# Graph attention on one core: TensorE's side work in pieces behind the value blocks instead of whole rounds

### What is the reference?

```python
feats   = einsum('bnf,hfo->bhno', h, kernel)
f_self  = einsum('bnf,hfd->hbnd', h, attention_kernel)
f_other = einsum('bnf,hfd->hbdn', h, attention_kernel_2)
a_h = a[None]
masked = a_h * einsum('hbnd,hbdm->hbnm', f_self, f_other)
masked = where(masked >= 0, masked, 0.2 * masked) / sqrt(16)
masked = masked + where(a_h == 0, -1e9, 0)
attn = softmax(masked, axis=-1) * where(a_h == 0, 0, 1)
node = relu(einsum('bhnm,bhmo->bhno', transpose(attn, (1, 0, 2, 3)), feats) + bias)
x = layernorm(x + node.transpose(0, 2, 1, 3).reshape(-1, N, 64))
```

### What does the change do?

Slots are numbered through a batch: 72, one behind each block of value matmuls (two per group). A round is issued in pieces, one per slot: one transpose of the features, 128 columns of a projection, two value-row matmuls, two transposes of an out round. The norm rounds stay whole. `PREP_SLOTS` gives the slots of each round, `OUT_SLOTS` those of an out round in each strip. ScalarE and VectorE empty `misc` behind unit `2 * (last slot)` (norms: one unit later). The strip's closing steps (`NUMER_AT`, `SUMS_AT`, `FINISH_AT`, `Y_AT`, `CENTER_AT`, `ROOT_AT`) and GpSimd's splits (`SPLITS_AT`) move to later units; the splits move from the first strip's last groups and the second's first into the second strip.

```diff
--- before.py
+++ after.py
@@ -81,25 +81,27 @@
 
 
 ORDER = (("s", 0), ("l", 0), ("s", 1), ("l", 1), ("v", 0), ("s", 2), ("l", 2), ("s", 3), ("l", 3), ("v", 1))
-PREP_AT = [4, 8, 28, 32, 36, 40, 44, 76, 84]
-PREP_LAG = 3
-OUT_AT = 12
-NUMER_AT = 5
-SUMS_AT = 9
-FINISH_AT = (None, 16, 18, 34, 44)
+PREP_SLOTS = ((1, 2, 3), (6, 7, 8), (15, 16, 17, 18), (21, 22, 23, 24), (27, 28, 29, 30),
+              (39, 40), (43,), (46,), (50,))
+SLOTS = 2 * NT
+TAKE_AT = [2 * slots[-1] for slots in PREP_SLOTS]
+OUT_SLOTS = (11, 12)
+NUMER_AT = 6
+SUMS_AT = 2 * OUT_SLOTS[-1]
+FINISH_AT = (None, 27, 29, 38, 46)
 Y_STEPS = 4
-Y_AT = {5: (0, 1), 6: (2, 3)}
-ROOT_AT = 47
+Y_AT = {7: range(4)}
+ROOT_AT = 49
 
 MASKS_AT = ({0: 0, 1: 1, 2: 2, 3: 3}, {3: 0, 4: 1, 5: 2, 6: 3}, {1: 0, 2: 1, 3: 2, 4: 3})
-SPLITS_AT = ({10: (0, 1), 11: (2,)}, {0: (3,), 1: (4,), 2: (5,)}, {})
+SPLITS_AT = ({}, {5: (0, 1), 6: (2,), 8: (3,), 9: (4,), 11: (5,)}, {})
 REFINE_AT = {5: range(0, 4), 6: range(4, 8), 7: range(8, 12)}
 SCALE_AT = 7
-CENTER_AT = 9
+CENTER_AT = 10
 ROOT_EVERY = 1
 
-_USES = [n for _, n in sorted([(v, n) for n, v in enumerate(PREP_AT)]
-                              + [(SV * k + OUT_AT, -1 - k) for k in range(NS)])]
+_USES = [n for _, n in sorted([(slots[0], n) for n, slots in enumerate(PREP_SLOTS)]
+                              + [(SLOTS * k + OUT_SLOTS[0], -1 - k) for k in range(NS)])]
 PREP_PLACE = [1 + _USES.index(k) for k in range(PREP_ROUNDS)]
 OUT_PLACE = [1 + _USES.index(-1 - k) for k in range(NS)]
 OUT_PLACE_LAST = [1, 2, 3]
@@ -516,24 +518,35 @@
                     m = nc.tensor.transpose(misc[:, 0:P], norm[:, :], ident[:, :])
                 m.then_inc(misc_full, 1)
 
-            def prep_round(buf, r, n):
+            def prep_piece(buf, r, k, n):
                 if r >= VALS_ROUNDS:
                     norms_round(r - VALS_ROUNDS, n)
                     return
-                pe.wait_ge(misc_free, n)
+                if k == 0:
+                    pe.wait_ge(misc_free, n)
                 if r < XT_ROUNDS:
-                    m = turn_x(misc, buf, r)
+                    j = 6 * r + 2 * k
+                    m = nc.tensor.transpose(misc[:, k * P:(k + 1) * P],
+                                            x_sb[buf][:, j:j + 2, :].rearrange("p j f -> p (j f)"), ident[:, :])
                 elif r < PROJ_ROUNDS:
-                    m = project(misc, r - XT_ROUNDS)
-                else:
-                    m = value_rows(misc, r - PROJ_ROUNDS)
-                m.then_inc(misc_full, 1)
-
-            def out_round(n):
-                pe.wait_ge(misc_free, n)
-                for j in range(SJ):
+                    t, c = [(t, c + i * P) for t0, t1, c in PROJ_TILES[r - XT_ROUNDS]
+                            for i, t in enumerate(range(t0, t1, 2))][k]
+                    m = nc.tensor.matmul(misc[:, c:c + P], w_proj[:, t % 2, :], xT[:, t // 2, :],
+                                         start=True, stop=True, skip_group_check=True)
+                else:
+                    for c in range(2 * k, 2 * k + 2):
+                        m = nc.tensor.matmul(misc[:, c * P:(c + 1) * P], xT[:, 4 * (r - PROJ_ROUNDS) + c, :],
+                                             w_val[:, :], start=True, stop=True, skip_group_check=True)
+                if k == len(PREP_SLOTS[r]) - 1:
+                    m.then_inc(misc_full, 1)
+
+            def out_piece(k, n):
+                if k == 0:
+                    pe.wait_ge(misc_free, n)
+                for j in range(2 * k, 2 * k + 2):
                     m = nc.tensor.transpose(misc[:, j * P:(j + 1) * P], o_sb[:, j * P:(j + 1) * P], ident[:, :])
-                m.then_inc(misc_full, 1)
+                if k == 1:
+                    m.then_inc(misc_full, 1)
 
             pe.sem_inc(misc_full, VALS_ROUNDS)
             pe.wait_ge(ident_ready, 1)
@@ -611,6 +624,18 @@
                 nc.tensor.transpose(z[:, 0, 0:P], row_max[:, :], ident[:, :]).then_inc(big_turned, 1)
                 pe.wait_ge(big_parts, at(b, PARTS, PARTS))
 
+            def misc_pieces(slot, b, first, last):
+                for r, slots in enumerate(PREP_SLOTS):
+                    if slot in slots and not last:
+                        if slot == PREP_SLOTS[0][0]:
+                            pe.wait_ge(x_in, at(b, 32, 64))
+                        prep_piece((b + 1) % XB, r, slots.index(slot), use(b, PREP_PLACE[r]))
+                k = slot // SLOTS
+                if slot % SLOTS in OUT_SLOTS and not (first and k == 0):
+                    if slot % SLOTS == OUT_SLOTS[0]:
+                        pe.wait_ge(numer_free, at(b, NS, k + 1))
+                    out_piece(OUT_SLOTS.index(slot % SLOTS), use(b, (OUT_PLACE_LAST if last else OUT_PLACE)[k]))
+
             def groups(b, par, first, last, large):
                 if large:
                     large_scores(b, par)
@@ -622,15 +647,6 @@
                     for op, i in ORDER:
                         v, g = n * UNITS + i, n - VALUES_LAG
                         if op == "s":
-                            if v in PREP_AT and not last:
-                                r = PREP_AT.index(v)
-                                if r == 0:
-                                    pe.wait_ge(x_in, at(b, 32, 64))
-                                prep_round((b + 1) % XB, r, use(b, PREP_PLACE[r]))
-                            if v % SV == OUT_AT and not (first and v == OUT_AT):
-                                k = v // SV
-                                pe.wait_ge(numer_free, at(b, NS, k + 1))
-                                out_round(use(b, (OUT_PLACE_LAST if last else OUT_PLACE)[k]))
                             score(v, b, par, large)
                         elif op == "l":
                             k = n * LIFTS + i - LIFT_LAG
@@ -640,6 +656,8 @@
                             values(g, b, par, i)
                         elif not first:
                             values(GB + g, b - 1, 1 - par, i)
+                        if op == "v":
+                            misc_pieces(2 * n + i, b, first, last)
                 for k in range(LB - LIFT_LAG, LB):
                     lift(k, b, par, large)
 
@@ -667,7 +685,8 @@
                 for half in range(2):
                     values(g, B - 1, 1, half)
             pe.wait_ge(numer_free, at(B, NS, 1))
-            out_round(use(B - 1, NS + 1))
+            for k in range(2):
+                out_piece(k, use(B - 1, NS + 1))
             pe.br("pe_done")
             batches(large_batch)
             nc.switch_bb("pe_done")
@@ -768,8 +787,8 @@
                         numer_out(b, st - 1)
                     if v % SV == SUMS_AT and not (first and st == 0):
                         sums_out(b, st, use(b, (OUT_PLACE_LAST if last else OUT_PLACE)[st]))
-                    if v + PREP_LAG in PREP_AT[:VALS_ROUNDS] and not last:
-                        n = PREP_AT.index(v + PREP_LAG)
+                    if v in TAKE_AT[:VALS_ROUNDS] and not last:
+                        n = TAKE_AT.index(v)
                         take(1 - par, n, use(b, PREP_PLACE[n]))
 
             batches(batch)
@@ -908,8 +927,8 @@
                     dve.sem_inc(big_parts, PARTS)
                 for v in range(VB):
                     relu_mask(v, b, par)
-                    if v - PREP_LAG in PREP_AT[VALS_ROUNDS:] and not last:
-                        n = PREP_AT.index(v - PREP_LAG)
+                    if v - 1 in TAKE_AT[VALS_ROUNDS:] and not last:
+                        n = TAKE_AT.index(v - 1)
                         norms(1 - par, n - VALS_ROUNDS, use(b, PREP_PLACE[n]), 3 * (b + 1))
                     k = v // SV
                     if v % SV in FINISH_AT and not (first and k == 0):
```

### Where does the old version spend its time?

The page is one execution under the profiler, slowest core; times in us unless marked ns, Lnnn a source line. Parts: engine busy times, 40 slices in busy tenths (PEclk is TensorE's granted clock), DMA queues, the critical chain, the costliest instruction groups (busy, mean ns, idle before and its releaser), DMA issues.

```text
span 854.0 us, 18749 instructions
## 1 busy us (share of the span) xinstructions
PE 765.0 (90%) x7260; PEld 244.5 (29%) x7260; DVE 736.6 (86%) x1337; ACT 668.9 (78%) x1293; POOL 312.6 (37%) x423
## 2 busy tenths in 40 slices
PE   4299998999999999999989999899999999999991
PEld 3023232322223223322323223232232322222230
DVE  2288998899988999889988899889998899999991
ACT  2288887878978888878878788787897888888881
POOL 3014522533615235144332353253361523522133
PEclk7599999999999999999999999999999999999996
DMA  9896697258883598555983569715877459753100
GB/s 249 220 254 112 205 248 196 53 94 231 218 210 73 153 179 209 177 112 195 181 187 117 111 201 262 202 54 92 233 220 208 77 133 180 220 165 56 15 20 20
DMA packets 195726, 135.39 MB, mean 159 GB/s; under 512 B 177488, under 2 KB 177488, under 8 KB 195632
## 3 DMA queue, kind: packets, MB, share of 16 engines
q1 hardware_dynamic: 192800, 131.65, 62.4%
q10 hardware_dynamic: 2832, 2.49, 1.5%
HBM read 87.79 MB, written 9.36 MB: 114 GB/s over the span
## 4 chain that ended last, share of the span: by engine, by line
PE 66%; DVE 23%; ACT 5%; issue 2%; DMA 2%; ACTq 1%; POOL 1%; POOLq 0%; DVEq 0%
PE z L560 30%; PE numer L592 29%; DVE z L855 19%; ACT probs L766 3%; PE misc L495 3%; PE misc L535 2%; PE misc L501 1%; ACT o_sb L725 1%; DMA w_val<-in_L_gnn_kernel 1%; PE misc L488 1%; DVE vs L880 1%; ACTq L228 1%; DVE nwt L882 1%; DMA other_st<-parts_dram 1%; PE z L495 1%
## 5 line engine op out<-in xcount | busy, mean ns | idle before, releaser
L855 DVE SCALAR_TENSOR_TENSOR z<-z,maskT 128x512 f32<-128x512 f32 (+1 forms) x1152 | 695.9, 674 | 81.4 <-PE z L560 80.9
L766 ACT ACTIVATE probs<-z 128x512 f32<-128x512 f32 (+1 forms) x1152 | 621.7, 592 | 150.6 <-PE z L560 136.2
L560 PE MATMUL z<-self_st,other_st 64*128 64x512 f16 (+1 forms) x2304 | 405.8, 382 | 34.7 <-DVE z L855 15.0
L592 PE MATMUL numer<-probs,vals 128*32 128x256 f32 (+1 forms) x4608 | 366.1, 390 | 23.4 <-ACT o_sb L725 23.4
L560 PEld LDWEIGHTS z<-self_st,other_st 64*128 64x128 f16 x2304 | 109.3, 93 | 354.4 <-ACT probs L766 213.3
L369 POOL TENSOR_SCALAR mask<-edges 128x1500 int16<-128x1500 f32 x96 | 138.6, 1444 | 41.2 <-DMA edges<-in_adj 34.2
L592 PEld LDWEIGHTS numer<-probs,vals 128*32 128x32 f32 x4608 | 92.0, 108 | 187.4 <-ACT probs L766 94.0
L403 POOL TENSOR_TENSOR sums<-sums,rden 128x256 f32<-128x256 f32 x24 | 14.9, 622 | 326.4 <-DVE rden L866 326.4
L422 POOL TENSOR_SCALAR mean<-mean 128x4 f32<-128x4 f32 x24 | 5.5, 227 | 126.7 <-DVE mean L869 126.7
L394 POOL TENSOR_TENSOR part<-proj,part 128x512 f16<-128x512 f32 x21 | 23.8, 1162 | 0.0
L495 PE MATMUL misc<-xT,w_proj 128*128 128x512 f32 (+1 forms) x56 | 23.7, 525 | 0.0
(11 more groups left out here) (64 smaller groups left out, 208.3 us busy)
## 6 DMA issues: line engine op xcount, KB each, us to landing
edges<-in_adj SPq DMA_DIRECT2D x88, 750.0 KB, 6.0
parts_dram<-part SPq DMA_DIRECT2D x14, 384.0 KB, 4.4
self_st<-parts_dram SPq DMA_DIRECT2D x56, 96.0 KB, 3.3
other_st<-parts_dram SPq DMA_DIRECT2D x56, 96.0 KB, 3.9
edges<-in_adj SPq DMA_DIRECT2D x8, 468.8 KB
x_sb<-in_x SPq DMA_DIRECT2D x8, 352.0 KB
out<-cent SPq DMA_DIRECT2D x8, 352.0 KB
maskT<-mask SPq DMA_TRANSPOSE x96, 4.2
```

Of the source, the lines that this page charges most:

```text
L560: return nc.tensor.matmul(z[:, v % BUFS, 0:WIDTH[st]], other_st[par][rows, h // RG, c * P:(c + 1) * P], self_st[par][rows, h // RG, st * W ...
L592: m = nc.tensor.matmul(numer[h * OW:(h + 1) * OW, cols], vals[par][:, c, h, :], probs[:, g % PROBS, h, cols], start=c == 0 and half == 0, ...
L766: nc.scalar.activation(slot, bank, ACT.Exp, scale=LOW).then_inc(expd, 1)
L855: nc.vector.scalar_tensor_tensor(bank, bank, FLOOR, maskT[(par + st) % 2][:, c, 0:WIDTH[st]], ALU.max, ALU.mult).then_inc(masked, 1)
```

### How long did it take before?

| | before |
|---|---|
| time, median of 3 (lowest to highest) | 855.62 us (855.41 to 859.92) |
| the profiled execution's own time, its span | 855.7 us, 854.0 us |
| TensorE matmuls busy | 765.0 us, 90% |
| VectorE busy | 736.6 us, 86% |
| ScalarE busy | 668.9 us, 78% |
| GpSimd busy | 312.6 us, 37% |
| mean granted TensorE clock | 0.964 |

### What was predicted before the run?

VectorE's masking was taken to set the pace, with TensorE close behind. Of 5.0 us to win per batch, 2.7 stay net, 19 us over seven batches, 17 us after ScalarE's bunched copies: 838 us, range 826 to 853.

### What happened to the run time?

The kernel now needs 3.2% more time.

The changed kernel takes 883.75 us (median of 4, 881.39 to 885.91) against 855.51 us (median of 4): a ratio of 1.032, interval 1.027 to 1.0365. It is slower by 28 us, where 838 us had been forecast.

The account below looks back on a forecast made before the run.

Parts of the forecast that it names:

- The other waits, at strip and batch ends, stay.: Waits outside the crowded rounds, where strips and batches end, were taken as unchanged, with no gain or loss counted.
- VectorE's share of them: VectorE's closing steps, now closer to their producers, were to cost about 0.5 us more per batch.
- The sum: Per batch 5.0 us to win, losses of which 1.8 us stay, about 0.5 us for closing steps: net 2.7 us.
- The price of a piece: A quarter projection at 0.28 us makes its block 1.39 us against 1.21; twelve lose 2.2 us per batch.
- merely spread matmul work: On TensorE, the change was said to remove no matmul work, only to spread it over blocks.
- the whole change win 17: Whole run: 19 us over seven batches with preparation, less a little for ScalarE's bunched copies, leaves 17 us won.
- What was to be won: Per batch 5.0 us: crowded rounds 3.0, three out rounds at 0.4, two rounds of feature transposes 0.8 (estimate).
- The rival for a slower time: Third strip's mask transposes, queued behind later splits, land 5 us late per batch: 35 us lost, about 873 us; slower 0.10.

### Why was the prediction wrong?

The main cause of the slowdown is the move of one ScalarE copy by one unit, which the prediction had not priced. At a strip's start TensorE may not begin the new strip's value blocks until ScalarE has copied the last strip's sums out of the only `numer` bank. `NUMER_AT`, the unit (one score matmul, masking and exponential) behind which the copy is made, went from 5 to 6, so one more exponential stands ahead of that copy on ScalarE, and TensorE, which works in order, holds back the score matmuls behind the value block meanwhile: its wait grew from 1.0 to 1.45 us per strip on average (23.4 and 33.3 us in 23). With this constant alone put back the changed kernel took 864.0 us instead of 883.75; with it alone changed the kernel before took 876.9 us instead of 856.2. Both ways that is 20 us of the 28. The preparation pieces cost 14 us more, and the other moved positions gave 5 us back.

- **"The other waits, at strip and batch ends, stay."** This sentence of the prediction is the step that failed. The change listed new values for all closing steps; they were read as moves of off-path work, with 0.5 us per batch for VectorE's share of them. That share was in fact small (VectorE's wait for the copied sums went from 4.0 to 5.3 us in the whole run), but the copy sits on the path that feeds VectorE. The sum had no term for it, though the chain was in the trace of the kernel before: TensorE idle 1.0 us at each strip, released by ScalarE's copy, 23.4 us in all. One exponential later made it 36.8 us there.
- **The price of a piece.** A quarter of a projection was put at 0.28 us, a quarter of the whole round. Alone between a value block and a score matmul it takes 0.42 us, so twelve of them take 5.0 us per batch against 3.2 us for three whole rounds of 1.06 us. Transposes went the same way: of the features 0.26 us alone and 0.48 us for three in a row, of the sums 0.37 us for a pair and 0.59 us for four. Nor did the change merely spread matmul work, as the prediction had it: a projection matmul of a whole round had 512 or 256 columns behind one load of weights, a piece has 128, and the 56 weight loads and matmuls of the projections became 168. With 0.1 us to spare per block (two maskings take 1.21 us, TensorE's work for them 1.11 us), the pieces lost more than the rounds they replaced. With the preparation rounds issued whole, each at the place of its last piece, and all else as changed, the kernel took 870.0 us: as pieces the rounds cost 14 us more, where the prediction had the whole change win 17. The Trainium skill, TensorE: Matmul & The Clock Gate, Step-by-step: what each phase is for, says that a stream of matmuls hides each one's drain behind the next while an isolated one cannot. The measured prices point the same way (0.42 against 1.06 / 4 = 0.27 us), but a piece here stands between other matmuls and is not isolated, and no run tells a drain from a weight load.
- **What was to be won.** That there was time to win in strip 1 holds: it took 36.6 us with preparation and 30.8 us in the eighth batch, which has none. But the work that moved into strip 2 costs there what it spared in strip 1: with the copy put back and the pieces kept, strip 1 took 35.0 us instead of 36.6, strip 2 35.4 instead of 33.2, strip 3 31.2 instead of 30.9 (medians of the batches with preparation). With whole rounds merely spaced further apart, and the copy put back, strip 1 took 33.4 us instead of 36.6 and strip 2 34.9 instead of 33.2.
- **The rival for a slower time** was late mask transposes, because GpSimd's splits moved behind unit 60. No wait of VectorE for them appears in the trace; the kernel was slower for other reasons.
- **What hid part of the loss.** With the copy, the preparation rounds and the out rounds all as before, and only the positions left changed, the kernel took 851.4 us, 4.8 us less than before. Two small steps of the layer norm's root on VectorE, 1.1 and 1.0 us each beside GpSimd's mask making, took 0.16 us each at their new place; over the run they fell from 13.5 to 3.4 us. How much of the 4.8 us is theirs no run shows. While its batches ran the trace of that kernel also has the granted clock at its lower level for 30.7 us, where the kernel before has 17.1; by the price given below the difference takes back about 6 us, as an estimate.

Of the 20 us, 13.4 us are the wait itself (33.3 to 19.9 us over the strips when the constant is put back, 23.4 to 36.8 us when it alone is moved in the kernel before). For the rest the clock is the likely cause, though no run holds it still. A strip in which the granted clock was at its lower level for 3.4 us took 1.2 to 1.6 us longer than the same strip of another batch without (37.5 against 35.9 us for strip 2 of the changed kernel). From the second batch's start to the last masking the clock was at that level for 34.1 us in the changed kernel and 20.5 us with the constant put back, for 17.1 us in the kernel before and 33.9 us with the constant moved alone. At 1.4 us for each 3.4 us the differences come to 6 to 7 us, an estimate, and with the 13.4 us of wait to 19 to 20 us; the profiled executions differ by 18.7 us (880.2 and 861.5) and 19.7 us (873.7 and 854.0). What sets off such a stretch stays open: in the changed kernel three stand right behind a strip's wait, while its other 20 waits have none, and the rest stand at batch starts, as some do in every kernel here.

### What carries over to other kernels?

Before small work is spread into the gaps of a busy engine, take the price of one piece as it stands alone between its neighbours, not as a share of the whole round, and set it against the spare time per gap: here 0.42 us against 0.1 us. In a diff that shifts many positions, look in the wait list of the kernel before for each moved instruction as a releaser; one that already releases the bottleneck's feeder (here 23 times, 1.0 us each) deserves a term of its own: here its delay showed in full, and one unit more cost 20 us.

### What did the hardware show that was not expected?

- Small matmuls on TensorE cost more when issued one by one between other streams than in a row: one transpose 0.26 us, a pair 0.37 us, four 0.59 us; 128 columns of a projection 0.42 us, 512 columns 1.06 us.
- In an otherwise full stretch, behind a wait of 1.56 us, the granted clock was 0.51 for 3.4 us (the lower level, 1.2 GHz): four score matmuls took 0.97 us instead of 0.61, eight value matmuls 1.08 us instead of 0.64. But this came behind three of the changed kernel's 23 waits (two of 1.56 us, one of 1.22 us), and behind none of the 23, of 0.42 to 1.07 us, with the copy put back. Each such stretch made its strip some 1.4 us longer.
- A VectorE instruction on 12 columns took 1.13 us while GpSimd was making masks from fp32 rows, and 0.16 us when GpSimd was idle. The Trainium skill, GPSIMD Engine Reference, 1. Specifications, says that GpSimd shares its SBUF interfaces with VectorE, with contention for VectorE instructions in a 2-port performance mode or with two SBUF inputs. The two times agree with sharing; no run here shows in which mode the instruction ran.
